# Moving the first group's row maxima into the projection, deepening its part buffers, and moving a bias

**Trace summary.** The page is one execution under the profiler, slowest core; times in us unless marked ns, Lnnn a source line. Parts: engine busy times, 40 slices in busy tenths (PEclk is TensorE's granted clock), DMA queues, the critical chain, the costliest instruction groups (busy, mean ns, idle before and its releaser), DMA issues. The chain is left out here.

```text
span 1674.4 us, 40320 instructions
## 1 busy us (share of the span) xinstructions
PE 1368.8 (82%) x12204; PEld 756.4 (45%) x12205; DVE 1092.6 (65%) x2447; ACT 866.8 (52%) x1382; POOL 715.7 (43%) x1372
## 2 busy tenths in 40 slices
PE   4459999999997659988465999999999955689882
PEld 2223433433332638777332343343333335487771
DVE  6468899999993762222373899898998736522223
ACT  2307777777775113333242377777777730233333
POOL 6502322223221627777573132222322346377774
PEclk9759999999998559999776699999999975599996
DMA  4962221222214201111378022222222151011126
GB/s 143 312 204 75 70 69 62 76 62 68 70 54 106 78 7 48 52 51 50 84 255 276 26 75 64 67 73 65 68 70 65 43 134 38 13 51 50 49 51 164
DMA packets 146064, 143.87 MB, mean 86 GB/s; under 512 B 21136, under 2 KB 130896, under 8 KB 145744
## 3 DMA queue, kind: packets, MB, share of 16 engines
q1 hardware_dynamic: 135952, 123.89, 24.6%
q0 software_dynamic: 9216, 18.89, 4.1%
q10 hardware_dynamic: 832, 0.33, 0.1%
HBM read 71.47 MB, written 70.78 MB: 85 GB/s over the span
## 5 line engine op out<-in xcount | busy, mean ns | idle before, releaser
L941 DVE TENSOR_REDUCE ab_ways<-ab_ring 128x1 f32<-128x512 f32 (+2 forms) x576 | 362.8, 684 | 40.6 <-PE ab_ring L803 21.2
L941 DVE TENSOR_REDUCE aa_ways<-aa_ring 128x1 f32<-128x512 f32 (+2 forms) x576 | 362.8, 685 | 40.6 <-PE aa_ring L803 20.8
L772 ACT ACTIVATE ab_prob<-ab_st 128x1024 f32<-128x1024 f32 (+3 forms) x384 | 294.8, 808 | 80.7 <-PE ab_st L862 76.1
L772 ACT ACTIVATE aa_prob<-aa_st 128x1024 f32<-128x1024 f32 (+3 forms) x384 | 294.8, 808 | 80.2 <-PE aa_st L862 75.7
L736 POOL TENSOR_SCALAR_AFFINE_SELECT ab_prob<-ab_prob 128x512 f32<-128x512 f32 x128 | 81.6, 637 | 289.4 <-ACT ab_prob L772 289.4
L736 POOL TENSOR_SCALAR_AFFINE_SELECT aa_prob<-aa_prob 128x512 f32<-128x512 f32 x128 | 81.6, 637 | 287.9 <-ACT aa_prob L772 287.9
L880 PE MATMUL ab_pv<-ab_prob,v 128*32 128x512 f32 (+3 forms) x1536 | 158.5, 501 | 1.4 <-POOL ab_prob L736 0.9
L880 PE MATMUL aa_pv<-aa_prob,v 128*32 128x512 f32 (+3 forms) x1536 | 157.0, 497 | 1.4 <-POOL aa_prob L736 0.9
L858 PE MATMUL ab_st<-qL,kL 48*128 48x512 bf16 (+3 forms) x768 | 133.7, 331 | 6.4 <-ACT ab_mrow L756 4.1
L858 PE MATMUL aa_st<-qL,kL 48*128 48x512 bf16 (+3 forms) x768 | 133.3, 330 | 6.5 <-ACT aa_mrow L756 4.1
L862 PE MATMUL ab_st<-qS,kS 48*128 48x512 bf16 (+3 forms) x768 | 132.0, 327 | 0.0
(11 more groups left out here) (318 smaller groups left out, 2429.2 us busy)
## 6 DMA issues: line engine op xcount, KB each, us to landing
qL<-qL_parts SPq DMA_DIRECT2D x128, 96.0 KB
kL<-kL_parts SPq DMA_DIRECT2D x128, 96.0 KB
attention_rows<-aa_oT SPq DMA_DIRECT2D x32, 256.0 KB, 2.0
attention_rows<-ab_oT SPq DMA_DIRECT2D x32, 256.0 KB, 2.0
qS<-qS_parts SPq DMA_DIRECT2D x128, 48.0 KB
kS<-kS_parts SPq DMA_DIRECT2D x128, 48.0 KB
w<-in_w SPq DMA_DIRECT2D x2, 2048.0 KB, 11.9
xnT<-attention_rows SPq DMA_DIRECT2D x8, 512.0 KB, 6.8
```

Source lines behind the costliest of these rows:

```text
L772: nc.scalar.activation(prob[u % PBUF][:, ROWG * x:ROWG * (x + 1), 0:n], st[bank][:, :, 0:n], ACT.Exp, scale=SCALE).then_inc(st_free, 1)
L941: nc.vector.tensor_reduce(dst, src, AX.X, ALU.max).then_inc(ring_free, 1)
```

**Timings so far.**

| | before |
|---|---|
| median of 3 runs | 1672.75 us |
| the profiled execution | 1676.15 us, span 1674.4 us |
| TensorE, matmuls | 1368.8 us busy (82%) |
| VectorE | 1092.6 us busy (65%) |
| ScalarE | 866.8 us busy (52%) |
| GpSimd | 715.7 us busy (43%) |
| mean granted TensorE clock | 0.882 of full speed |

**Task.**

```python
x = x + attn_a(layernorm(x), ...)
x = x + ffn(layernorm(x), ...)
x = x + attn_b(layernorm(x), ...)
x = x + ffn(layernorm(x), ...)
# attn_a and attn_b, in outline:
scores = einsum('bhqd,bhkd->bhqk', q, k) / sqrt(8)
scores = where(causal, scores, -inf)
attn = softmax(scores, axis=-1)
out = einsum('bhqk,bhkd->bhqd', attn, v)
return out @ Wo + bo          # attn_a has no bo here
```

**Change tried.**

- `project` gets the row maxima of group 0 behind its last chunk: all 18 steps in layer a, 9 in layer b (`LATE_STEP`). They use two new PSUM banks; in exchange the transposes and the latent product have one bank each instead of two. What is left of the steps stays in `attention`. The code of a step moves to a class `Maxima`, the same products and reductions as before.
- The part buffers hold 4 chunks in layer a and 3 in layer b, instead of 2.
- The first half of group 1's load is issued by ScalarE at the end of `project`. In `attention`, the first maxima are sent ahead of the second half of that load.
- GpSimd cuts the first maxima before it clears used semaphores and copies the values, not after.
- The output bias of layer b is added to `x` by GpSimd within `attention`, 512 columns in every second group, instead of 128 columns at a time in `close_attention`.

```diff
+class Maxima:
+    def fill(self, k, par, step, out, free, ready):      # the products of a step, as in attention before
...
+    def take(self, step, r, bank, free):                 # its reduction on VectorE, as row_max before
...
+    def join(self, half, joined):                        # as join_max before
...
 def project(..., latent, spent, depth, steps):
+        qk_bank, v_bank, ring = ps("qk"), ps("v"), ps("ring")
+        parts = [[sb(f"parts{i}_{s}", [P, PARTS, CH], BF16) for s in range(2)] for i in range(depth)]
+        norm = Norm(nc, ctx, tag, x, xn, xnT, ident, one_and_half, banks=1)
...
         @block.tensor
+            def fill(step):
+                def free(r):
+                    if step >= 1:
+                        pe.wait_ge(ring_free, ROWG * (step - 1) + r + 1)
+                for half, first in ((0, 0), (1, LOW_STEPS)):
+                    if step == first:
+                        pe.wait_ge(loaded[half][0], NL)
+                maxima.fill(k, 0, step, ring, free, ring_ready)
...
                 if c + 1 < N:
                     norm.turn(pe, c + 1)
+            for step in range(steps):
+                fill(step)
...
         @block.scalar
-                    if c >= 2:
-                        act.wait_ge(stored[s][c % 2], 16 * STORES[s] * (c // 2))
+                    if c >= depth:
+                        act.wait_ge(stored[c % depth], 16 * sum(STORES) * (c // depth))
...
+            for i in range(2):
+                act.wait_ge(stored[i], 16 * sum(STORES))
+            load_group(nc, act, k, loaded, 1, 1, 0)
...
         @block.vector
+            for step in range(steps):
+                for r in range(ROWG):
+                    dve.wait_ge(ring_ready, ROWG * step + r + 1)
+                    maxima.take(step, r, ring[r], ring_free)
+                if step + 1 in (LOW_STEPS, len(STEPS)):
+                    dve.wait_ge(ring_free, ROWG * (step + 1))
+                    maxima.join(halves, joined)
+                    halves += 1
...
 def attention(..., spent, x, bo, steps):
         @block.sync
-            load(1, 1, 0)
-            load(1, 1, 1)
             sp.wait_ge(st_free, 1)
             send(0, 0)
+            load(1, 1, 1)
             for dst, src in later:
                 sp.dma_start(dst, src).then_inc(later_in, 16)
...
         @block.gpsimd
-            for s in spent:
-                nc.gpsimd.sem_clear(s)
-            nc.gpsimd.memset(zero[:], 0.0)
+            nc.gpsimd.memset(zero[:], 0.0).then_inc(zero_set, 1)
+            pool.wait_ge(zero_set, 1)
+            cut_max(0, 0)
             values(0, 0)
-            pool.wait_ge(v_set, 1)
-            cut_max(0, 0)
+            for s in spent:
+                nc.gpsimd.sem_clear(s)
...
+                    if u == 7 and par == 0 and bo is not None:
+                        tiles = x[:].rearrange("p (n t) d -> p n t d", t=4)[:, nth, :, :]
+                        nc.gpsimd.tensor_tensor(tiles, tiles, bo[:].unsqueeze(1).broadcast_to([P, 4, D]),
+                                                ALU.add).then_inc(biased, 1)
...
         @block.tensor
-            pe.wait_ge(lo_loaded[0], NL)
-            pe.wait_ge(hi_loaded[0], NL)
-            for step in range(len(STEPS)):
-                maxima(0, step, ROWG * step, ROWG * step % RING)
-                if step == LOW_STEPS + 3:
-                    turn_max(0, 0, 0, 0)
+            turn_max(0, 0, 0, 0)
+            for step in range(steps, len(STEPS)):
+                at = ROWG * (step - steps)
+                fill(0, step, at, at % RING)
...
 def close_attention(...):
-                if bo is not None and n < N:
-                    for t in range(4 * n, 4 * n + 4):
-                        nc.gpsimd.tensor_tensor(x[:, t, :], x[:, t, :], bo[:], ALU.add).then_inc(biased, 1)
...
-                    if bo is not None:
-                        dve.wait_ge(biased, 4 * n + 4)
```

More of the change, by code:

```diff
@@ L182, with __init__ @@
 class Norm:
-    def __init__(self, nc, ctx, tag, x, xn, xnT, ident, one_and_half):
+    def __init__(self, nc, ctx, tag, x, xn, xnT, ident, one_and_half, banks):
         sb = lambda n, s: ctx.enter_context(nc.sbuf_tensor(f"{tag}_{n}", s, F32))
@@ L195, in __init__ @@
         self.w = sb("w", [P, 4])
-        self.bank = [ctx.enter_context(nc.psum_tensor(f"{tag}_xT{i}", [P, CH], F32)) for i in range(2)]
+        self.bank = [ctx.enter_context(nc.psum_tensor(f"{tag}_xT{i}", [P, CH], F32)) for i in range(banks)]
         self.steps, self.rooted, self.xn_ready, self.xn_pool = (sem("norm_steps"), sem("rooted"), sem("xn_ready"),
@@ L263, in turn @@
         self.wait_xn(pe, c + 1)
-        if c >= 2:
-            pe.wait_ge(self.copied, c - 1)
+        banks = len(self.bank)
+        if c >= banks:
+            pe.wait_ge(self.copied, c - banks + 1)
         for i in range(4):
-            last = nc.tensor.transpose(self.bank[c % 2][:, i * P:(i + 1) * P], self.xn[:, 4 * c + i, :], self.ident[:])
+            last = nc.tensor.transpose(self.bank[c % banks][:, i * P:(i + 1) * P], self.xn[:, 4 * c + i, :], self.ident[:])
         last.then_inc(self.turned, 1)
@@ L348, in load_group, with __init__ @@
                                           [[S, n], [ROWG * n * S, SLOTS], [1, CH]])).then_inc(loaded[half][par], 16)
+class Maxima:
+    def __init__(self, nc, ways, mx):
+        self.nc, self.ways, self.mx = nc, ways, mx
+    def fill(self, k, par, step, out, free, ready):
+        qL, kL = k["qL"], k["kL"]
+        what, half, i, s = STEPS[step]
+        q, kk, first = qL[par], kL[par], half * CH
+        rows = [slice(64 * r, 64 * r + LROWS) for r in range(ROWG)]
+        all64 = [slice(64 * r, 64 * r + 64) for r in range(ROWG)]
+        tiles = [o[:].rearrange("p (t k) -> p t k", t=4) for o in out]
+        place = [k["place"][a, :].unsqueeze(1) for a in all64]
+        if what == "past":
+            for r in range(ROWG):
+                free(r)
+                self.nc.tensor.matmul(out[r][:], q[rows[r], half, s, i * P:(i + 1) * P], kk[rows[r], s, 0:CH],
+                                      start=True, stop=True).then_inc(ready, 1)
+        elif what == "across":
+            for t in range(SLOTS):
+                for r in range(ROWG):
+                    if t == 0:
+                        free(r)
+                    mm = self.nc.tensor.matmul(out[r][:, 256 * t:256 * (t + 1)], q[rows[r], half, t, 2 * P:3 * P],
+                                               kk[rows[r], t, first:first + 2 * P], start=True, stop=True)
+                    if t == SLOTS - 1:
+                        mm.then_inc(ready, 1)
+        elif what == "below":
+            for r in range(ROWG):
+                free(r)
+                self.nc.tensor.matmul(out[r][:, 0:P], q[rows[r], half, s, P:2 * P], kk[rows[r], s, first:first + P],
+                                      start=True, stop=True)
+            for r in range(ROWG):
+                self.nc.tensor.matmul(out[r][:, P:CH], q[rows[r], half, s, 3 * P:4 * P],
+                                      kk[rows[r], s, first:first + 3 * P], start=True,
+                                      stop=True).then_inc(ready, 1)
+        else:
+            for a in range(2):
+                for r in range(ROWG):
+                    if a == 0:
+                        free(r)
+                    self.nc.tensor.matmul(tiles[r][:, :, 64 * a:64 * (a + 1)], k["mask"][all64[r], a, :],
+                                     place[r].broadcast_to([64, 4, 64]),
+                                          start=(a == 0), stop=False, skip_group_check=True)
+            for b, t in enumerate(POSITIONS):
+                for r in range(ROWG):
+                    mm = self.nc.tensor.matmul(tiles[r][:, b, :], q[rows[r], half, s, t * P:(t + 1) * P],
+                                               kk[rows[r], s, first + t * P:first + (t + 1) * P],
+                                               start=False, stop=True, skip_group_check=True)
+                    if b == len(POSITIONS) - 1:
+                        mm.then_inc(ready, 1)
+    def take(self, step, r, bank, free):
+        what, half, i, s = STEPS[step]
+        to = self.ways[half]
+        if what == "past":
+            dst, src = to[:, r, s, POSITIONS.index(i), BY_PAST:BY_PAST + 1], bank[:]
+        elif what == "across":
+            dst, src = to[:, r, :, POSITIONS.index(2), 0], bank[:].rearrange("p (s k) -> p s k", s=SLOTS)
+        else:
+            src = bank[:].rearrange("p (t k) -> p t k", t=4)
+            if what == "diagonal":
+                dst = to[:, r, s, :, BY_DIAGONAL]
+            else:
+                last = POSITIONS.index(1) * WAYS + WAYS - 1
+                dst = to[:, r, s, :, :].rearrange("p i w -> p (i w)")[:, last:last + 4]
+        self.nc.vector.tensor_reduce(dst, src, AX.X, ALU.max).then_inc(free, 1)
+    def join(self, half, joined):
+        out = self.mx[half][:].rearrange("p r (s b a) -> p (r s) a b", s=SLOTS, a=2)
```

(125 more changed lines are left out.)

65 lines of the change are left out of this document (32 added, 33 removed).

**Estimate beforehand.** From projection to attention, at each barrier, the path was taken as a chain of stages that do not overlap. Savings of 5 (layer a) + 9 (layer b) + 9 (bias) = 23 us gave 1649 us, between 1638 and 1660.

**Outcome.** Faster: a run takes 1.1% less time than it did.

The changed kernel takes 1652.13 us (median of 4, 1650.23 to 1660.72) beside 1671.78 us for the kernel before (median of 4). The ratio is 0.9886, 95% interval 0.9845 to 0.9928, so about 19.7 us less. The profiled execution took 1653.24 us with a span of 1651.5 us; TensorE's mean granted clock was 0.888.

A forecast was written before the change was run, and what follows sets the result against it.

The forecast's parts named there:

- Layer b's maxima, forecast 9 us: Layer b, barrier to first scores: half the steps remain, about 12 us, cut ahead of them; 23.4 - 13 - 1.5 = 9 us saved.
- The bias, forecast 9 us: Layer b's closing block: VectorE waited 11.7 us for GpSimd's bias; 9 us of it counted, GpSimd having room in the attention.
- Layer a, forecast 5 us: Layer a, barrier to attention: first scores 14 us earlier, but fifth unit only near 125 instead of 129.84, keeping 5 us.
- Its last step: Layer a: second half's maxima, sent behind weights taking 11.9 us to land, hold the fifth unit until some 27 us after the barrier.
- weights that delay nothing: Layer a: if the expert weights do not delay the second half's maxima, 9 us more are saved.
- the term ahead of it: End of the projection: loads pulled forward and the ring of two banks put the barrier off by 2 us.
- 14 us had been forecast there: Layer a's first scores: about 7 us of work left after the barrier, so 23.4 - 7 - 2 = 14 us earlier.
- The way to a slower kernel: Both layers: barriers some 15 us late each, TensorE at its lower clock behind the weights; about 1682 us; chance of slower 0.03.

**Why the prediction was nearly right, and where it was wrong.**

The forecast was 1649 us, 23 us less than before, as a sum of 5 us in layer a, 9 us at layer b's first group and 9 us for the bias. Measured were 1652.13 us, 19.7 us less. The main cause is the work taken out of two serial stretches of layer b. The row maxima of the first group, half of them moved under the projection's stores, brought its first scores 10.6 us forward in the profile, relative to the projection's start (96.1 us instead of 106.8); with these steps put back alone the stretch was 107.1 us again and the kernel took 1665.8 us. The output bias, moved from the closing block into the attention, freed VectorE of 11.7 us of waiting for GpSimd and shortened the closing stretch, from the attention's last output copy to the last residual add, by 9.8 us (50.6 to 40.7); with the bias put back alone the 11.7 us returned and the kernel took 1666.8 us, in whose profile the clock of layer b's projection was the lower one too. Layer a contributed nothing.

That the total came within 3.3 us of the forecast is partly luck. Layer a fell short of its 5 us by all of them, while layer b's two parts came out 2.4 us above their 9 us each.

*Layer b's maxima, forecast 9 us.* Right, and by the way that was forecast: 13 us from the barrier to the first scores and a barrier 1.5 us late were expected, 12.7 us and 0.2 us were measured (the latter from the projection's start), so 10.6 us were gained where TensorE's granted clock at the projection's end averaged 0.80 of full speed. Where it was 0.54, the moved maxima started late, ended after the stores, and 4.1 us were left. That dependence was not foreseen.

*The bias, forecast 9 us.* Right: 9.8 us between the traces of before and after, 11.6 us between those with and without the bias in the closing block. GpSimd had the room for it: eight adds of 1.27 us in the attention, and no engine waited for them.

*Layer a, forecast 5 us.* Its last step was right: the maxima of the group's second half are sent behind 4 MB of expert weights, and the fifth of a group's twelve units of scores, which needs them, waits for that send until about 27 us after the barrier. Measured were 26.1 us (103.78 to 129.85). With the two weight loads issued behind that send instead, the unit started at 119.50, and the kernel took 1640.85 us, 11.3 us less; the forecast gave 9 us for weights that delay nothing. The step that failed is the term ahead of it: loads pulled forward and a ring of two banks were to put the barrier off by 2 us. In layer a it came 8.7 us later (95.11 to 103.78), so that the 26.1 us behind it end at 129.85 and not near 125, and the 5 us are gone. The 36 reductions of the maxima, with the last join of their results, took 31.2 us through two banks in the projection (71.90 to 103.13), 24.7 us through three banks in the attention before (95.91 to 120.56). The rows show where, here for the same kind of step, before and then after (the idle time stands in brackets):

```profile
117.26 1.29 DVE L941 TENSOR_REDUCE aa_ways<-aa_ring 128x4 f32<-128x512 f32 x2 [0.43 <-PE aa_ring L833]
...
101.56 1.29 DVE L424 TENSOR_REDUCE ways<-pa_ring 128x4 f32<-128x512 f32 x2 [1.03 <-PE pa_ring L403]
```

In the steps on the diagonal blocks VectorE idles 1.03 us ahead of a pair of reductions, 0.43 us before; in the plain steps a reduction takes 0.69 us in the mean (16 in 11.01 us), 0.61 us before (22 in 13.41). By the code, with two banks the first bank of a step is filled only when that of the step before has been reduced, while with three a further bank is free; a third bank in the projection was not tried, so this reason is argued. That it is the length of the maxima is shown: with half the steps the barrier came 7.8 us earlier, at 95.98. With all of them the weights were issued at 116.50, after their time before the change (near 115), and all of the 9.9 us won at the first scores was waited away (14 us had been forecast there). Worse, the 10.22 us in which TensorE stood still cost it the higher clock: 0.73 of full speed instead of 1.00 from 130 to 140 us, where the kernel before, and the one with the weights behind the send, had 1.00. An output of the first groups was stored 2.5 us late (155.45 instead of 152.96), and the attention ended 4.1 us late.

*The way to a slower kernel* that the forecast named, late barriers and a TensorE that falls to its lower clock behind the weights, did happen in layer a, at half the size: 8.7 us for the barrier instead of 15, and only there.

Whether layer a is a loss and not only a zero is not settled. In the three profiled kernels with this layer a (the changed one, and those with the bias or with layer b's maxima put back) its attention ends at 534.9, 533.1 and 533.0 us, beside 530.7 before: 2.3 to 4.1 us late; but the blocks behind it, which nothing changed, give that back. The times allow an estimate. Against the kernel before, the whole change saves 1.14%, without the bias 0.41%, without layer b's maxima 0.41%. If parts add up, the two are worth 0.73% each, 12 us, and what is left, layer a above all, is -0.32%, 5 us lost. The intervals of 0.15% to 0.4% on either side make that some 8 us either way, so zero is not excluded, and the lower clock in layer b's projection, seen with the bias put back, spoils the adding up.

**What to carry to other kernels.**

Work moved ahead of a barrier comes sooner, and so does all that is queued behind it: ask of each bulk load what small transfer will now be issued after it, and put the small one first; here two lines of order were worth 11 us. Work hidden under a transfer is free only while it ends first, so reckon its length with the buffers it has in its new place, and at the lower clock level. Where several parts of a change share a total, check each at fixed points of both traces: 10, 10 and nothing looked like one gain of 20, and the part that gave nothing hid 11 us that two lines brought out.

**What the runs showed of the hardware that was not expected.**

Here a small DMA was not saved by another queue. In the one profile with the 4 MB of weights issued by ScalarE, SyncE's loads of 0.2 to 0.5 KB took 11.6 to 12.4 us to land instead of 2.0 to 2.3 us. The Trainium skill, *DMA: Bandwidth & Descriptors*, section *Issuing engines are not separate DMA queues*, says that DMAs end up on the same 16 engines whichever engine starts them, and that several issuers only save issue time; this run agrees, with 127.04 us for the waiting unit instead of 119.50 us when the weights come later. The same page, section *Queues, rings and completion order*, says that each DMA engine takes turns between queues at packets. That would let a small transfer pass; if it did here, it was too little to see.

The clock of TensorE at the end of layer b's projection differs between traces of the same code: 5.4 us for one of its last chunks in the changed kernel, 9.4 us in the kernel with the bias put back (2.4 and 1.2 GHz), and 6.0 to 6.6 us at the barrier. What decides which it is, the traces don't show. In the trace of the kernel before there was room for it: TensorE's last product of the projection ended at 902.9, and the stores ended the projection near 916.7. With the maxima behind the last chunk there is none.
